# Replacing fp32 projections by three fp32r products of two-part splits, with a ring of 6 exponential tiles

### What is the reference?

```python
D, H, Dh = 256, 16, 16
x = layernorm(x_in)                            # (16, 1024, 256), per row
q, k, v = split(x @ w_qkv.T + b_qkv)           # 16 heads of 16
q, k = rope(q, k)                              # xe*cos - xo*sin, xe*sin + xo*cos
p = softmax(where(causal, q @ k.T / 4, -inf))  # per head, 1024 x 1024
attn = (p @ v) @ w_out.T + b_out
gate = softmax(x @ router_w.T + router_b).astype(bfloat16)     # 8 experts
mid = x @ lora_A                               # rank 8
ffn = x @ base_w.T + base_b + 2 * einsum(mid, lora_B, gate)
out = x_in + attn + ffn
```

### What does the change do?

The fp32 operands of QK, V, the base product of F and CS become fp32r pairs: a high part, which is the value written as fp32r, and a low part, which is the rest written as fp32r. Each former fp32 product becomes three fp32r products (high x high, high x low, low x high), and CS two, as its other operand is 0 or 1. The LoRA product inside F, and PV and O, stay as they were. ScalarE writes the high part of `xnT` (T) and of the weights (WH) and cos/sin (AH); VectorE writes the low part of `xnT` (TL, 128x512, eight in all) and of cos/sin (AL); GpSimd writes the low part of the weights (WL, four). The whole weights and the angles land in tiles of the `pt` ring before it is used, and the ring has 6 tiles and not 10. The orders of all engines and the list of banks are new.

```diff
--- before.py
+++ after.py
 NBANK = 8
-PT_RING = 10
+PT_RING = 6
...
-    CS.0.3 CS.0.2 CS.0.0-1 T.0.0-1 V.0.0-1 QK.0.1 T.0.3 QK.0.0 T.0.2 V.0.3 V.0.2 QK.0.5 QK.0.3 QK.0.6 VB.0.0 QK.0.2 QK.0.4 GT.0.0 QK.0.7 F.0.0 F.0.2-3
-    F.0.1 MAX.0.0-1 T.1.1 T.1.0 MAX.0.2-3 QK.1.0-1 T.1.3 MAX.0.4-5 V.1.1 MAX.0.6-9 MT.0.0 QK.1.5 T.1.2 MAX.0.10-12 QK.1.4 MAX.0.13-15 QK.1.2-3 MAX.0.16
-    E.0.0 QK.1.7 E.0.1 MAX.0.17 QK.1.6 MAX.0.18 V.1.0 MAX.0.19 E.0.2 V.1.2 MT.0.1 MAX.1.0 E.0.3 MAX.1.1-2 E.0.4 MAX.1.3-5 V.1.3 E.0.5 PV.0.0 E.0.6
...
+    T.0.0 CS.0.2 CS.0.0-1 CS.0.3 T.0.1-3 QK.0.1 QK.0.0 V.0.0-3 QK.0.3 QK.0.2 QK.0.7 QK.0.5 QK.0.4 VB.0.0 QK.0.6 GT.0.0 F.0.2-3 F.0.1 F.0.0 MAX.0.0-1
+    T.1.0 MAX.0.2 T.1.1 MAX.0.3-5 QK.1.0 T.1.3 T.1.2 QK.1.1 V.1.1 V.1.0 MAX.0.6-7 QK.1.4 MT.0.0 MAX.0.8 QK.1.3 MAX.0.9 QK.1.2 MAX.0.10-12 V.1.2 QK.1.5
+    MAX.0.13 V.1.3 MAX.0.14 E.0.0 MAX.0.15 E.0.1 MAX.0.16 E.0.2 MAX.0.17-18 QK.1.7 MAX.0.19 E.0.3 QK.1.6 PV.0.0-1 MT.0.1 MAX.1.0 E.0.4 MAX.1.1-3 PV.0.2
...
+    AH.0.0 T.0.0 CS.0.1-2 WH.0.0 T.0.1 CS.0.3 T.0.2 WH.0.2 T.0.3 CS.0.0 V.0.0-1 hi.0.0 V.0.2 WH.0.1 WH.0.3 V.0.3 GE.0.0 GT.0.0 K0.0.0 hi.0.1 hi.0.3
...
+    S.0.0-1 N.0.0 S.0.2 AL.0.0 N.0.1 S.0.3 TL.0.0 N.0.2-3 TL.0.1 S.1.1 TL.0.3 QK.0.1 QK.0.0 TL.0.2 sum.0.0 S.1.2 lo.0.0 S.1.0 GL.0.0 QK.0.2 GA.0.0
+    VB.0.0 QK.0.3 QK.0.7 sum.0.1 S.1.3 QK.0.6 lo.0.1 QK.0.5 F.0.1 QK.0.4 F.0.0 MAX.0.0 F.0.3 MAX.0.1 TL.1.0 MAX.0.2 TL.1.1 MAX.0.3 F.0.2 MAX.0.4 QK.1.0
...
+    R.0.0-3 WL.0.0 MB.0.0 WL.0.2 WL.0.1 BJ.0.0 WL.0.3 R.1.0 R.1.2 N.1.0 R.1.1 B.0.2 B.0.1 B.0.3 B.0.0 sum.0.3 R.1.3 N.1.1 lo.0.3 sum.0.2 N.1.2-3 lo.0.2
...
-        wqk = sb("wqk", [P, KD, 4, P])
+        wqk_lo = sb("wqk_lo", [P, KD, 4, P])
+        wqk_hi = sb("wqk_hi", [P, KD, 4, P])
         bqk = sb("bqk", [P, 4])
         minus_bqk = sb("minus_bqk", [P, 4])
-        wv = sb("wv", [P, KD, D + NML])
+        wv_lo = sb("wv_lo", [P, KD, D + NML])
+        wv_hi = sb("wv_hi", [P, KD, D + NML])
         br = sb("br", [P, E])
-        base = sb("base", [P, KD, D])
+        base_lo = sb("base_lo", [P, KD, D])
+        base_hi = sb("base_hi", [P, KD, D])
...
-        xnT = sb("xnT", [P, KD, T])
+        xnT = [sb(f"xnT_{part}", [P, KD, T]) for part in ("hi", "lo")]
...
-        angles = oc[0:DH, 0, :]
-        sel_angles = oc[0:DH, 1, 0:2 * P].rearrange("p (s n) -> p s n", n=P)
+        angles = pt[2][0:DH, :, :].rearrange("p a t -> p (a t)")
+        base = pt[3][:, :, 0:D]
+        wv = pt[4][:].rearrange("p a t -> p (a t)")[:, 0:KD * (D + NML)].rearrange("p (k n) -> p k n", k=KD)
+        wqk = pt[5][:].rearrange("p k (n w) -> p k n w", n=4)
+        angles_hi, angles_lo = qs[SETS - 1][0:DH, 0, :], qs[SETS - 1][0:DH, 1, :]
+        sel_angles = ks[SETS - 1][0:DH, 0, 0:2 * P].rearrange("p (s n) -> p s n", n=P)
...
+        def weight_of(n):
+
+            if n < GROUPS:
+                pair = slice(2 * n, 2 * n + 2)
+                return wqk[:, :, pair, :], wqk_hi[:, :, pair, :], wqk_lo[:, :, pair, :], wqk_landed[n]
+            if n == GROUPS:
+                return wv, wv_hi[:], wv_lo[:], wv_landed
+            return base, base_hi[:], base_lo[:], weight_landed["base"]
...
+                    elif before[0] == "T":
+                        pe.wait_ge(*made("TL", *before[1:]))
...
-                    pe.wait_ge(*made("T", b, c))
+                    pe.wait_ge(*made("TL", b, c))
                 if b == 0:
-                    pe.wait_ge(wqk_landed[g], 16)
+                    pe.wait_ge(*made("WL", 0, g))
+                cols = slice(half * HALF, (half + 1) * HALF)
                 for k in range(KD):
-                    last = nc.tensor.matmul(bank, wqk[:, k, 2 * g + eo, :], xnT[:, k, half * HALF:(half + 1) * HALF], start=(k == 0), stop=(k == KD - 1))
+                    w_hi, w_lo = fr(wqk_hi[:, k, 2 * g + eo, :]), fr(wqk_lo[:, k, 2 * g + eo, :])
+                    x_hi, x_lo = fr(xnT[0][:, k, cols]), fr(xnT[1][:, k, cols])
+                    nc.tensor.matmul(bank, w_hi, x_hi, start=(k == 0), stop=False)
+                    nc.tensor.matmul(bank, w_hi, x_lo, start=False, stop=False)
+                    last = nc.tensor.matmul(bank, w_lo, x_hi, start=False, stop=(k == KD - 1))
                 last.then_inc(signal["pe", "QK"], 1)
 
             def expand_angles(n):
                 bank = free_banks("CS", 0, n)
                 half, table = divmod(n, 2)
                 if TURN["pe", ("CS", 0, n)] == 1:
-                    pe.wait_ge(angles_landed, 16)
-                nc.tensor.matmul(bank, sel_angles[:, table, :], angles[:, half * HALF:(half + 1) * HALF], start=True, stop=True).then_inc(signal["pe", "CS"], 1)
+                    pe.wait_ge(*made("AL", 0, 0))
+                cols = slice(half * HALF, (half + 1) * HALF)
+                nc.tensor.matmul(bank, fr(sel_angles[:, table, :]), fr(angles_hi[:, cols]), start=True, stop=False)
+                nc.tensor.matmul(bank, fr(sel_angles[:, table, :]), fr(angles_lo[:, cols]), start=False, stop=True).then_inc(signal["pe", "CS"], 1)
 
             def project_v(b, c):
                 bank = free_banks("V", b, c)
-                pe.wait_ge(*made("T", b, c))
+                pe.wait_ge(*made("TL", b, c))
                 if TURN["pe", ("V", b, c)] == 1:
-                    pe.wait_ge(wv_landed, 16)
+                    pe.wait_ge(*made("WL", 0, GROUPS))
                 for m in range(2):
-                    i = 2 * c + m
+                    dst, cols = bank[:, m, 0:D + NML], slice((2 * c + m) * P, (2 * c + m + 1) * P)
                     for k in range(KD):
-                        last = nc.tensor.matmul(bank[:, m, 0:D + NML], xnT[:, k, i * P:(i + 1) * P], wv[:, k, :], start=(k == 0), stop=(k == KD - 1))
+                        x_hi, x_lo = fr(xnT[0][:, k, cols]), fr(xnT[1][:, k, cols])
+                        nc.tensor.matmul(dst, x_hi, fr(wv_hi[:, k, :]), start=(k == 0), stop=False)
+                        nc.tensor.matmul(dst, x_hi, fr(wv_lo[:, k, :]), start=False, stop=False)
+                        last = nc.tensor.matmul(dst, x_lo, fr(wv_hi[:, k, :]), start=False, stop=(k == KD - 1))
                 last.then_inc(signal["pe", "V"], 1)
 
             def values_bias():
@@ -611,12 +640,15 @@
                 bank = free_banks("F", b, c)
                 pe.wait_ge(*made("GT", b, 0))
                 if TURN["pe", ("F", b, c)] == 1:
-                    pe.wait_ge(weight_landed["base"], 16)
+                    pe.wait_ge(*made("WL", 0, GROUPS + 1))
                     pe.wait_ge(weight_landed["lora"], 16)
                 for n in range(2):
                     dst, i = bank[:, n * D:(n + 1) * D], 2 * c + n
                     for k in range(KD):
-                        nc.tensor.matmul(dst, xnT[:, k, i * P:(i + 1) * P], base[:, k, :], start=(k == 0), stop=False)
+                        x_hi, x_lo = fr(xnT[0][:, k, i * P:(i + 1) * P]), fr(xnT[1][:, k, i * P:(i + 1) * P])
+                        nc.tensor.matmul(dst, x_hi, fr(base_hi[:, k, :]), start=(k == 0), stop=False)
+                        nc.tensor.matmul(dst, x_hi, fr(base_lo[:, k, :]), start=False, stop=False)
+                        nc.tensor.matmul(dst, x_lo, fr(base_hi[:, k, :]), start=False, stop=False)
                     last = nc.tensor.matmul(dst, gmT[:, i // 2, :], lora[:, i % 2, :], start=False, stop=True)
...
+            def weight_high(n):
+                whole, hi, _, landed = weight_of(n)
+                act.wait_ge(landed, 16)
+                nc.scalar.activation(fr(hi), whole, ACT.Copy).then_inc(signal["act", "WH"], 1)
...
+                elif r == 2:
+                    act.wait_ge(*made("AL", 0, 0))
+                elif r > 2:
+                    for n in {3: (GROUPS + 1,), 4: (GROUPS,), 5: (0, 1)}[r]:
+                        act.wait_ge(*made("WL", 0, n))
...
-                    drain(xnT[:, :, idx * 256:(idx + 1) * 256], bank_of("T", b, idx).rearrange("p (k n) -> p k n", k=KD), kind, b, idx)
+                    drain(fr(xnT[0][:, :, idx * 256:(idx + 1) * 256]), bank_of("T", b, idx).rearrange("p (k n) -> p k n", k=KD), kind, b, idx)
+                elif kind == "AH":
+                    act.wait_ge(angles_landed, 16)
+                    nc.scalar.activation(fr(angles_hi), angles, ACT.Copy).then_inc(signal["act", "AH"], 1)
...
+            def transposed_low(b, c):
+                dve.wait_ge(*made("T", b, c))
+                hi, lo = (part[:, :, c * 2 * P:(c + 1) * 2 * P] for part in xnT)
+                nc.vector.tensor_tensor(fr(lo), bank_of("T", b, c).rearrange("p (k n) -> p k n", k=KD), hi, ALU.subtract).then_inc(signal["dve", "TL"], 1)
+
+            def angles_low():
+                dve.wait_ge(*made("AH", 0, 0))
+                nc.vector.tensor_tensor(fr(angles_lo), angles, angles_hi, ALU.subtract).then_inc(signal["dve", "AL"], 1)
...
+            def weight_low(n):
+                whole, hi, lo, _ = weight_of(n)
+                pool.wait_ge(*made("WH", 0, n))
```

(27 more changed lines are left out.)

72 lines of the change are left out of this document (29 added, 43 removed).

### What does the profiler show before the change?

One profiled execution on the slowest core, in us unless ns is written; L12 is line 12 of the kernel. 1 busy time (PEld: TensorE's weight loads), 2 busy tenths in 40 slices (PEclk: granted clock), 3 DMA queues, 4 the chain that ended last, 5 costly groups with the idle time before them and its releaser, 6 DMA issues.

```text
span 331.4 us, 6173 instructions; the slowest of 8 cores (322.7 to 331.4 us)
## 1 busy us (share of the span) xinstructions
PE 309.2 (93%) x2337; PEld 175.9 (53%) x2337; DVE 236.6 (71%) x319; ACT 173.2 (52%) x203; POOL 116.9 (35%) x173
## 2 busy tenths in 40 slices
...
GB/s 165 277 28 22 207 173 82 210 127 94 168 33 162 0 2 109 170 141 7 144 175 7 113 123 98 116 48 175 22 117 110 2 43 31 67 32 58 16 2 190
DMA packets 23113, 32.02 MB, mean 97 GB/s; under 512 B 7404, under 2 KB 13164, under 8 KB 23084
## 3 DMA queue, kind: packets, MB, share of 16 engines
...
q10 hardware_dynamic: 512, 0.79, 1.1%
...
...
## 4 chain that ended last, share of the span: by engine, by line
PE 56%; issue 9%; SPq 8%; POOL 7%; ACT 6%; DVE 6%; DMA 6%; DVEq 0%; ACTq 0%; POOLq 0%
PE psum L728 17%; PE psum L706 10%; PE psum L676 10%; ACT pt L824 5%; DVE pmax L947 4%; PE psum L573 4%; PE psum L633 4%; PE psum L683 3%; PE psum L619 3%; DMA bo<-bo_in_dram 2%; DMA sc<-rsum_dram 2%; POOL xn L1063 2%; SPq L453 2%; SPq L484 1%; POOL rot L337 1%
## 5 line engine op out<-in xcount | busy, mean ns | idle before, releaser
L947 DVE TENSOR_REDUCE pmax<-psum 128x2 f32<-128x1024 f32 (+3 forms) x160 | 172.2, 1113 | 29.6 <-PE psum L683 15.9
L824 ACT ACTIVATE pt<-psum 128x1024 f32<-128x1024 f32 x144 | 142.9, 1034 | 78.3 <-PE psum L706 76.6
L728 PE MATMUL psum<-pt,v_aug 128*17 128x512 f32 (+3 forms) x768 | 77.6, 492 | 1.4 <-ACT pt L824 1.2
L676 PE MATMUL psum<-ks,qs 48*128 48x512 f32 (+3 forms) x384 | 69.3, 387 | 3.4 <-ACT pt L824 1.4
L706 PE MATMUL psum<-qs,ks 50*128 50x512 f32 (+3 forms) x384 | 67.4, 391 | 3.8 <-ACT pt L824 1.2
L1086 POOL TENSOR_SCALAR_AFFINE_SELECT pt<-pt 128x256 f32<-128x256 f32 (+1 forms) x48 | 23.0, 482 | 101.0 <-ACT pt L824 100.5
L706 PEld LDWEIGHTS psum<-qs,ks 50*128 50x128 f32 x384 | 33.5, 186 | 42.6 <-ACT pt L824 14.7
L676 PEld LDWEIGHTS psum<-ks,qs 48*128 48x128 f32 x384 | 34.4, 185 | 36.6 <-issue 11.9
L1081 POOL TENSOR_SCALAR_AFFINE_SELECT pt<-pt 128x256 f32<-128x256 f32 x64 | 24.5, 406 | 35.8 <-ACT pt L824 35.7
L683 PE MATMUL psum<-maskr,identr 64*128 64x128 f32 (+1 forms) x384 | 35.5, 261 | 0.0
L683 PEld LDWEIGHTS psum<-maskr,identr 64*128 64x128 f32 x384 | 34.1, 187 | 2.0
...
## 6 DMA issues: line engine op xcount, KB each, us to landing
...
```

The lines of the kernel that those rows point to most:

```text
L676: last = nc.tensor.matmul(bank[:, a, n * w:(n + 1) * w], fr(qset[rows, p, i * P:(i + 1) * P]), fr(kset[rows, p, key0:key0 + w]), start=(n ...
L728: last = nc.tensor.matmul(values_of(q, half)[32 * h:32 * h + VC, f:HALF], v_aug[b][:, jj, g * QH + h, :], src[:, a, at:at + HALF - f], sta ...
L824: nc.scalar.activation(pt_of(q, r)[:], bank_of("E", q, r), ACT.Exp, scale=SCORE_SCALE).then_inc(signal["act", "E"], 1)
L947: nc.vector.tensor_reduce(pmax[:, :, pairs[0]:pairs[-1] + 1, i, c], src, AX, ALU.max).then_inc(signal["dve", "MAX"], 1)
```

### What were the times without the change?

| | |
|---|---|
| median of 3 runs | 330.88 us (330.23 to 333.62) |
| profiled execution, its own time | 333.18 us |
| its span, slowest core (of 322.7 to 331.4) | 331.4 us |
| TensorE (PE) busy | 309.2 us, 93% of the span |
| VectorE (DVE) busy | 236.6 us, 71% |
| ScalarE (ACT) busy | 173.2 us, 52% |
| GpSimd (POOL) busy | 116.9 us, 35% |
| mean granted TensorE clock, by core | 0.979 to 0.995 |

### Faster or slower?

Run time went up by 4.3%.

The changed kernel took 345.56 us (median of 4 runs, 345.39 to 345.78) against 330.77 us before (330.23 to 333.62): a ratio of 1.0433, 95% interval 1.0331 to 1.0534. It is 14.8 us slower, where 8 us faster had been forecast.

The account below looks back on a forecast made before the run. TensorE was taken to bound the kernel almost everywhere. Savings of 5.8 (q/k), 2.9 (v) and 3.6 us (cos/sin), less about 3 lost in base, gave 9 to 10 us, of which 8 were kept: 323 us, range 315 to 330.

Parts of the forecast that it names:

- the sum: TensorE time over q/k, v, cos/sin and base products: 9 to 10 us less, of which 8 us were kept.
- The second preparation hangs on GpSimd as before, but starts earlier: Preparing batch entry 1: still tied to GpSimd's normalising and sums, but beginning earlier; no size of its own given.
- TensorE time that goes is mostly gained: Whole kernel: TensorE bounds it almost everywhere, so its savings mostly reach the end, except where batch entry 1 is prepared.
- The prices of products: TensorE's products: 0.24 us for one fp32r matmul of 512 columns, scaled by columns; an fp32 record 0.45 us.
- the cost of changing formats: Fp32 LoRA product after each base group: the change from fp32r costs 0.43 instead of 0.24 us, 6 us over 32.
- q/k: q/k projections on TensorE: 28.8 us become 23.0, 5.8 us less.
- v: v projection on TensorE: 15.4 us become 12.5, 2.9 us less.
- cos/sin: Spread of cos/sin at the start: 7.2 us on TensorE fall by about half, 3.6 us less.
- The base product: Base product in F: cheaper records save 3.2 us, format changes cost 6 us, so it loses about 3 us.
- The ring of 6: Attention's smaller ring: costs little, as each weighted product stays five or six exponentials behind its scores.
- The forecast's own way to the other side: Format changes and longer projection chains leave TensorE waiting for VectorE, ring waits in all eight quads: near 335 us; slower 0.08.

### Why was the prediction wrong?

**The outcome.** It was forecast that cheaper products take 9 to 10 us off TensorE and that 8 us of that reach the end: 323 us. The kernel took 345.6 us, 14.8 more than before. Two things make that up.

**The largest part is a granted clock of 0.81 on some pairs of cores.** In the profiled execution cores 0, 1, 4 and 5 had it from 66 to about 225 us, outside stretches at half clock, and ended at 343.4 to 343.6 us; the other four, with the same work at 1.00 in that time, ended at 328.3 to 331.3 us. The metric takes the slowest core, and each of four executions had such a pair. In two later sessions, both on one chip, the same kernel, four and six executions, had mean clocks of 0.93 to 0.96 on every core, so no lasting 0.81, and took 335.5 and 335.3 us. So about 10 of the 14.8 us are this clock.

What sets it off stays open. By 66 us all eight cores had idled for 4 us, had been granted half clock, and were back at 1.00 in their fp32r v and q/k products; four of them then went to 0.81 and four did not, so that sequence does not decide it by itself. Such a lowered clock also came once in 19 executions of the kernel before in one session (363.4 us, 0.82 to 0.86 on one die), and in two of 16 executions of the old orders with fp32r products (343.3 us, 0.87 to 0.92 on one die, and 350.9 us, 0.82 to 0.84 on the other), so it needs neither an fp32r projection nor the new orders. It never came in 48 executions of kernels with the new orders in the later sessions. What is left open is why it came in every execution of the first measurement. The Trainium skill, "TensorE: Matmul & The Clock Gate", part 1, tells of a peak-current limit that takes a whole die to 13/16 of the clock (0.81) once three of its cores run dense matmuls. The trace agrees on the value, but not on the whole die: cores 0 and 1 had it while cores 2 and 3 of the same die did not. In the execution of 350.9 us all four cores of a die had mean clocks of 0.82 to 0.84.

**The rest is the new orders and what came with them, which the prediction took as free.** This part came in every session. With the new orders, the ring of 6 and the low parts written, but the old fp32 products, the kernel took 342.8 us, 4.1% more than before; with the old orders and fp32r products it took 328.2 and 328.5 us, 0.9% and 1.3% less. The changed kernel beside the second of these took 335.3 us, so 6.8 us lie in the new orders, the work on the low parts and the ring of 6 together, although the kernel with the old orders still made cos/sin in fp32. Within the new orders the fp32r products did give about what was forecast: from 4.1% above the kernel before to 1.1 to 1.6% above it, an estimate of 8 to 10 us across sessions. So the saving that was forecast did come in the changed kernel; the failed step is that the new orders stood in the sum at nothing, and with the low parts and the ring they cost 12 us when the products are dear and some 7 when they are cheap.

Where these 12 us go is known in part. The new orders put the transposes of chunks 3 and 2 of batch entry 1 right behind the first q/k product, where TensorE arrives at 53.5 us and GpSimd, full since 35 us, delivers at 57.6 us, a wait of 2.2 to 4.1 us (0.9 us for GpSimd before); and little work stands between the maxima of the second half of quad 0 and its scores, a wait of 2.6 to 3.3 us (0.5 us before). Behind each wait the clock is at 0.50 (1.2 GHz) for some us, behind the second for 8 to 14. Small products put into the first wait alone took the kernel from 335.5 to 332.5 us; into both, from 335.3 to 332.1 us. So about 3 us are the first wait's half clock. The second's could not be told from nothing in the kernel's time: by the traces filling it brought the cores forward by some 3 us at about 120 us, and the slowest of them lost that again in a new half clock at 192 to 198 us. Some 4 us remain between the filled kernel and the old orders; they were not taken apart. In the first 40 us TensorE idled for 6.4 to 7.2 us in the changed kernel, against 3.7 us before and in the old orders with fp32r products; it waited there 1.1 to 2.0 us for the low part of the angles, 0.7 to 0.8 us for normalised rows and 0.7 us for an operand of the LoRA product.

**"The second preparation hangs on GpSimd as before, but starts earlier" failed.** That was the forecast's step on the waits. The row of before had shown GpSimd busy for 9.82 of 10 us at 40 to 50 us. Its chain (normalising, sums and low parts of q and k, bias rows) did not get shorter, so what TensorE saved ahead of it became waiting. Even in the old orders, with products some 10 us cheaper, the kernel gained only 3 to 4 us by the ratios: on the slowest core TensorE waited 4.9 us for transposed rows and its clock fell to 0.55 to 0.84 in four stretches of 6 us. So "TensorE time that goes is mostly gained" does not hold for the kernel as it was.

**The prices of products were about right, the cost of changing formats was not.** q/k: six products of 0.23 us against four records of 0.43 by spacing, 0.32 x 16 = 5.1 us less (forecast 5.8). v: six of 0.125 against four of 0.23, 2.7 us less (forecast 2.9). cos/sin: 3.7 us against 7.1, 3.4 less (forecast 3.6). The base product was forecast to lose 3 us by the change from fp32r to fp32 before each LoRA product; in the trace a half of F fell from 1.30 to 1.14 us, 0.16 x 16 = 2.6 us less. The 1.14 us are six fp32r products of 0.12 us and the LoRA product's two records of some 0.21 us, with nothing over for a change of format. The 0.43 us that the forecast took as its price was the spacing of two scores ahead of fp32 weighted values; right behind in the same trace it is 0.33 us ahead of such values (100.23 to 100.56 us) and 0.33 us ahead of fp32r scores as well (99.66 to 99.99 us). There are also 16 LoRA products and not 32. That makes some 14 us less on TensorE and not 9 to 10; the error went the other way and can't explain the outcome.

**The ring of 6 was rightly taken as cheap, as far as the traces go.** It was not run alone. With the new orders, the ring of 6 and fp32 products the last five quads, between the fourth and the last transposition of maxima, took 132.4 to 133.8 us on the eight cores, against 134.6 to 138.2 before. So the new orders lose their time ahead of that: they were at the fourth one at 161 to 166 us, the kernel before at 146 to 151.

**The forecast's own way to the other side** named format changes, waits on VectorE and ring waits in all quads, ending near 335 us. That is the time without the 0.81, but the agreement is luck: the base product shows no cost of format changes, the waits on VectorE are the 2 to 3 us at the start, and the large waits are for GpSimd and for a DMA of maxima, in the first 115 us.
